# Opening of an AdaLN block: columns and own tokens on ScalarE, another order of two loads; gates in the last down weights; a square root on ScalarE

### What does this kernel compute?

```python
# x (2, 512, 256), 16 heads of 128; 64 experts of width 96, top 8
mod = (silu(c) @ wmod).reshape(B, 6, 1, 256)
sa, ca, ga, sb, cb, gb = mod[:, 0], ..., mod[:, 5]      # shift, scale, gate for attention; same for experts
ga, gb = clamp(ga), clamp(gb)                           # magnitude at least 0.25, sign kept
h = layernorm(x) * (1 + ca) + sa
x = x + ga * attention(h, Wqkv, Wout)
h = layernorm(x) * (1 + cb) + sb
top, selected = top_k(h @ gate_w, 8)
routing = softmax(top)
x = x + gb * sum_e routing_e * (silu(h @ gate_e) * (h @ up_e)) @ down_e
```

### Which lines change?

- The shift columns are computed first, into another PSUM bank than the scale columns; ScalarE instead of VectorE copies both and makes both halves of the own tokens' `h_own`.
- The load of the first query weights is issued ahead of the last 128 tokens.
- The matmuls on zeros go from 12 to 14, the warming ones ahead of the first query from 3 to 5.
- Second layernorm: `sqrt(var + eps)` on ScalarE and a reciprocal on VectorE, in place of an addition on VectorE and a power on GpSimd. Two small activations bring in the table of the square root and that of the exponential.
- The routing weights are normalised before the experts. GpSimd multiplies the down weights of the last two groups by the gate; those groups are summed in a bank of their own, and the other fourteen are gated and added to the residual meanwhile.

```diff
-WARM, WARM_QUERY = 12, 3
+WARM, WARM_QUERY = 14, 5
+FOLDED = 2
@@ sync
+            load_wq(0)
             sp.dma_start(x_rest[:, KT - 2, :], x_in[:, (KT - 1) * DIM:KT * DIM]).then_inc(x_last_loaded, 16)
-            load_wqk(0)
+            load_wk(0)
@@ gpsimd
-            layernorm_rstd(KT, KT + 1, 4)
+            pool.wait_ge(gates_done, 2)
+            pool.wait_ge(up_ready, EG - 2)
+            for n in range(EG - FOLDED, EG):
+                pool.wait_ge(down_loaded[n % PLACES], loads(n))
+                weights = down[n % PLACES][:].rearrange("p (k d) -> p k d", d=DIM)
+                nc.gpsimd.tensor_tensor(weights, weights, gates[:, 1:2, :].broadcast_to([P, FT, DIM]), ALU.mult).then_inc(down_gated, 1)
@@ scalar
+            act.wait_ge(shift_a_ready, 1)
+            nc.scalar.activation(cols_a[:, 0:DC, :], column_view(shift_bank, 1), ACT.Copy).then_inc(cols_a_done, 1)
+            act.wait_ge(scale_a_ready, 1)
+            nc.scalar.activation(cols_a[:, DC:2 * DC, :], column_view(scale_bank, 1), ACT.Identity,
+                                 bias=one_col[:, 0:1]).then_inc(cols_a_done, 1)
             act.wait_ge(cols_a_done, 2)
-            act.wait_ge(xt_own_ready, 2)
-            nc.scalar.activation(h_own[:, 1, :], bank[3][:, 0:P], ...)
+            for c in range(DC):
+                act.wait_ge(xt_own_ready, c + 1)
+                nc.scalar.activation(h_own[:, c, :], bank[2 + c][:, 0:P], ...).then_inc(h_own_done, 1)
...
+            nc.scalar.activation(std[:, 0:1], eps_col[:], ACT.Sqrt)
+            act.wait_ge(aggr_done, 4)
+            nc.scalar.activation(std[:, 1:2], mean_var[:, KT, 1:2], ACT.Sqrt, bias=eps_col[:, 0:1]).then_inc(std_done, 1)
...
+            nc.scalar.activation(std[:, 0:1], eps_col[:], ACT.Exp)
@@ vector
-            dve.wait_ge(cols_a_ready, 2)
-            ... both column copies and h_own[:, 0, :], between the statistics of the middle and the last tokens
...
-            token_variance(KT, KT + 1, 4)
+            nc.vector.bn_aggr(mean_var[:, KT, :], bn[:, KT, :]).then_inc(aggr_done, 1)
             nc.vector.tensor_copy(x1[:], out_bank[:, 0:DIM]).then_inc(x1_done, 1)
+            dve.wait_ge(std_done, 1)
+            nc.vector.reciprocal(rstd[:, KT:KT + 1], std[:, 1:2]).then_inc(rstd_done, 1)
...
+            nc.vector.tensor_scalar(routing[:], kept[:], kept_inv[:, 0:1], None, ALU.mult).then_inc(routing_done, 1)
...
-            dve.wait_ge(down_done, EG)
-            nc.vector.scalar_tensor_tensor(out=moe_gated[:], in0=down_bank[:, 0:DIM], scalar=kept_inv[:, 0:1], in1=gates[:, 1, :], ...)
+            dve.wait_ge(down_done, EG - FOLDED)
+            nc.vector.tensor_tensor(moe_gated[:], down_bank[:, 0:DIM], gates[:, 1, :], ALU.mult).then_inc(moe_gated_done, 1)
             dve.wait_ge(moe_gated_done, 1)
-            nc.vector.tensor_tensor(y[:], moe_gated[:], x1[:], ALU.add).then_inc(y_done, 1)
+            nc.vector.tensor_tensor(base[:], moe_gated[:], x1[:], ALU.add).then_inc(base_done, 1)
+            dve.wait_ge(down_done, EG)
+            nc.vector.tensor_tensor(y[:], tail_bank[:, 0:DIM], base[:], ALU.add).then_inc(y_done, 1)
@@ tensor
-            columns(head_bank, wmod_scale_a, 1, 1, wmod_scale_loaded, cols_a_ready)
-            columns(head_bank, wmod_shift_a, 0, 1, wmod_shift_loaded, cols_a_ready)
+            columns(shift_bank, wmod_shift_a, 1, wmod_shift_loaded, shift_a_ready)
+            columns(scale_bank, wmod_scale_a, 1, wmod_scale_loaded, scale_a_ready)
```

More of the change, by code:

```diff
@@ L112, in build_program @@
         rstd = sb(ctx, "rstd", [P, KT + 1])
+        one_col = sb(ctx, "one_col", [P, 1])
+        eps_col = sb(ctx, "eps_col", [P, 1])
+        std = sb(ctx, "std", [P, 2])
         we_hi = [sb(ctx, f"we_hi{i}", [P, GU_PARTS, PART], F32R) for i in range(EARLY)]
@@ L177, in build_program @@
         kept_inv = sb(ctx, "kept_inv", [P, 1])
+        routing = sb(ctx, "routing", [P, EXPERTS])
         silu_g = [sb(ctx, f"silu_g{i}", [P, GF]) for i in range(2)]
@@ L184, in build_program @@
         moe_gated = sb(ctx, "moe_gated", [P, DIM])
+        base = sb(ctx, "base", [P, DIM])
         y = sb(ctx, "y_sb", [P, DIM])
@@ L195, in build_program @@
         gate_bank, up_bank, ht_bank, down_bank, logit_bank = bank[0:2], bank[2:4], bank[4:6], bank[6], bank[7]
+        shift_bank, scale_bank = out_bank, head_bank
+        tail_bank = logit_bank
         cond_loaded, x_own_loaded = sem("cond_loaded"), sem("x_own_loaded")
@@ L206, in build_program @@
         ident_zeroed, ident_ready, silu_c_done = sem("ident_zeroed"), sem("ident_ready"), sem("silu_c_done")
-        cols_a_ready, cols_a_done = sem("cols_a_ready"), sem("cols_a_done")
+        shift_a_ready, scale_a_ready, cols_a_done = sem("shift_a_ready"), sem("scale_a_ready"), sem("cols_a_done")
+        one_ready, eps_ready, std_done = sem("one_ready"), sem("eps_ready"), sem("std_done")
         cols_b_ready, cols_b_done = sem("cols_b_ready"), sem("cols_b_done")
@@ L212, in build_program @@
         xt_ready = sem("xt_ready")
-        xt_own_ready, h_own_dve_done, h_own_act_done = sem("xt_own_ready"), sem("h_own_dve_done"), sem("h_own_act_done")
+        xt_own_ready, h_own_done = sem("xt_own_ready"), sem("h_own_done")
         keys_hi_done, keys_lo_done, xn_hi_done, xn_lo_done = sem("keys_hi_done"), sem("keys_lo_done"), sem("xn_hi_done"), sem("xn_lo_done")
@@ L233, in build_program @@
         ht_ready, ht_done, ht_lo_done, down_done = sem("ht_ready"), sem("ht_done"), sem("ht_lo_done"), sem("down_done")
-        moe_gated_done, y_done = sem("moe_gated_done"), sem("y_done")
+        moe_gated_done, base_done, y_done = sem("moe_gated_done"), sem("base_done"), sem("y_done")
+        routing_done, down_gated = sem("routing_done"), sem("down_gated")
         def loads(n):
@@ L259, in wait_low_down, with column_view @@
                 eng.wait_ge(late_down_lo_done, n - EARLY + 2)
+        def column_view(src, mods):
+            return src[:, 0:mods * DC * COL].rearrange("p (m r) -> p m r", r=COL)[:, :, 0:2]
         def wq_of(g, c, j):
@@ L416, in _ @@
             nc.gpsimd.memset(minus_half[:], -0.5).then_inc(half_ready, 1)
+            nc.gpsimd.memset(one_col[:], 1.0).then_inc(one_ready, 1)
+            nc.gpsimd.memset(eps_col[:], EPS).then_inc(eps_ready, 1)
             pool.wait_ge(ident_zeroed, 1)
@@ L537, in _ @@
             nc.scalar.activation(probe[:, 1:2], cond[:, 0:1], ACT.Exp)
+            act.wait_ge(shift_a_ready, 1)
+            nc.scalar.activation(cols_a[:, 0:DC, :], column_view(shift_bank, 1), ACT.Copy).then_inc(cols_a_done, 1)
+            act.wait_ge(one_ready, 1)
+            act.wait_ge(scale_a_ready, 1)
+            nc.scalar.activation(cols_a[:, DC:2 * DC, :], column_view(scale_bank, 1), ACT.Identity,
+                                 bias=one_col[:, 0:1]).then_inc(cols_a_done, 1)
             act.wait_ge(cols_a_done, 2)
-            act.wait_ge(xt_own_ready, 2)
-            nc.scalar.activation(h_own[:, 1, :], bank[3][:, 0:P], ACT.Identity, scale=cols_a[:, DC + 1, 0:1],
-                                 bias=cols_a[:, 1, 0:1]).then_inc(h_own_act_done, 1)
+            for c in range(DC):
+                act.wait_ge(xt_own_ready, c + 1)
+                nc.scalar.activation(h_own[:, c, :], bank[2 + c][:, 0:P], ACT.Identity, scale=cols_a[:, DC + c, 0:1],
+                                     bias=cols_a[:, c, 0:1]).then_inc(h_own_done, 1)
             q_copy(0)
@@ L599, in _ @@
                 o_high_half(half)
+            act.wait_ge(eps_ready, 1)
+            nc.scalar.activation(std[:, 0:1], eps_col[:], ACT.Sqrt)
+            act.wait_ge(aggr_done, 4)
+            nc.scalar.activation(std[:, 1:2], mean_var[:, KT, 1:2], ACT.Sqrt, bias=eps_col[:, 0:1]).then_inc(std_done, 1)
             act.wait_ge(cols_b_done, 2)
@@ L664, in low_down @@
                                         ALU.subtract).then_inc(late_down_lo_done, 1)
-            def column_view():
-                return head_bank[:, 0:2 * DC * COL].rearrange("p (m r) -> p m r", r=COL)[:, :, 0:2]
             def qk_low(g):
@@ L803, in _ @@
             token_stats(KT, KT + 1, lambda t: out_bank[:, 0:DIM])
-            token_variance(KT, KT + 1, 4)
+            dve.wait_ge(stats_done, KT + 1)
+            nc.vector.bn_aggr(mean_var[:, KT, :], bn[:, KT, :]).then_inc(aggr_done, 1)
             nc.vector.tensor_copy(x1[:], out_bank[:, 0:DIM]).then_inc(x1_done, 1)
+            dve.wait_ge(std_done, 1)
+            nc.vector.reciprocal(rstd[:, KT:KT + 1], std[:, 1:2]).then_inc(rstd_done, 1)
             dve.wait_ge(x1_done, 1)
@@ L808, in _ @@
             dve.wait_ge(cols_b_ready, 1)
-            both = column_view()
+            both = column_view(head_bank, 2)
             nc.vector.tensor_copy(cols_b[:, 0:DC, :], both[:, 0:DC, :]).then_inc(cols_b_done, 1)
@@ L836, in _ @@
             nc.vector.reciprocal(kept_inv[:], kept_sum[:]).then_inc(kept_inv_done, 1)
+            dve.wait_ge(kept_inv_done, 1)
```

(33 more changed lines are left out.)

### What does the profiler show before the change?

How to read it: one execution, slowest core, us unless ns; L and a number is a source line. 1 busy time by engine, 2 the same in 40 slices (tenths; PEclk the granted TensorE clock), 3 DMA queues, 4 the chain that set the end, 5 groups by cost and what they waited for, 6 DMA issues and landing times.

```text
span 160.2 us, 3227 instructions; the slowest of 8 cores (155.7 to 160.2 us)
## 1 busy us (share of the span) xinstructions
PE 153.1 (96%) x949; PEld 140.9 (88%) x949; DVE 96.4 (60%) x218; ACT 90.4 (56%) x160; POOL 62.8 (39%) x48
## 2 busy tenths in 40 slices
PE   6499999999999999999999999999999999999991
PEld 6499989888898888988898897999999999999980
DVE  1235544793236812478249946499999999973302
ACT  3401756478656678566778112797888757622220
POOL 1111046559999679999999301000000000000000
PEclk9956999999999999999999999999999999999999
DMA  4899989999995000399995005999999200000000
GB/s 66 243 319 346 253 285 307 301 330 317 330 323 242 4 2 0 115 290 285 297 323 232 5 4 133 311 266 304 346 341 393 79 0 0 0 4 0 0 0 33
DMA packets 8048, 29.76 MB, mean 186 GB/s; under 512 B 992, under 2 KB 1504, under 8 KB 7520
## 3 DMA queue, kind: packets, MB, share of 16 engines
q1 hardware_dynamic: 7744, 29.30, 57.1%
q10 hardware_dynamic: 288, 0.26, 0.8%
HBM read 29.43 MB, written 0.13 MB: 185 GB/s over the span
## 4 chain that ended last, share of the span: by engine, by line
PE 91%; DMA 4%; DVE 1%; issue 1%; POOLq 0%; ACTq 0%; DVEq 0%
PE bank L1145 7%; PE bank L1154 7%; PE bank L1146 7%; PE bank L1187 6%; PE bank L922 5%; PE bank L892 5%; PE bank L890 5%; PE bank L938 5%; PE bank L891 5%; PE bank L988 5%; PE bank L989 5%; PE bank L995 5%; PE bank L969 4%; DMA wmod_scale_a<-wmod 4%; PE bank L1011 3%; PE bank L1167 3%
## 5 line engine op out<-in xcount | busy, mean ns | idle before, releaser
L658 DVE TENSOR_TENSOR gu_lo<-gu,we_hi 128x768 fp32r<-128x768 f32 x24 | 26.3, 1108 | 0.0
L517 ACT ACTIVATE we_hi<-gu 128x768 fp32r<-128x768 f32 x32 | 25.3, 846 | 0.0
L1145 PE MATMUL bank<-we_hi,h_hi 128*128 128x384 f32 x64 | 23.3, 364 | 0.0
L1146 PE MATMUL bank<-gu_lo,h_hi 128*128 128x384 f32 x64 | 21.5, 336 | 0.0
L849 DVE SCALAR_TENSOR_TENSOR hidden<-bank,kept,silu_g 128x96 f32<-128x96 f32 x64 | 15.8, 316 | 7.7 <-PE bank L1154 6.4
L383 POOL TENSOR_TENSOR probs<-probs,row_inv 128x512 f32<-128x512 f32 x16 | 16.4, 1041 | 4.8 <-DVE row_inv L684 4.8
L1154 PE MATMUL bank<-we_hi,h_lo 128*128 128x384 f32 x64 | 16.5, 338 | 0.0
L472 ACT ACTIVATE probs<-bank,neg_max 128x512 f32<-128x512 f32 x16 | 11.0, 688 | 7.4 <-DVE neg_max L679 7.4
L688 DVE TENSOR_TENSOR pt_lo<-bank,pt_hi 128x512 fp32r<-128x512 f32 x16 | 10.7, 687 | 7.3 <-ACT pt_hi L480 7.2
L405 POOL TENSOR_TENSOR gu_lo<-gu,we_hi 128x768 fp32r<-128x768 f32 x8 | 14.5, 1835 | 0.0
L890 PE MATMUL bank<-keys_hi,qk_hi 128*128 128x512 f32 x32 | 13.8, 431 | 0.0
(11 more groups left out here) (128 smaller groups left out, 338.2 us busy)
## 6 DMA issues: line engine op xcount, KB each, us to landing
gu<-experts SPq DMA_DIRECT2D x16, 768.0 KB, 12.9
down<-experts SPq DMA_DIRECT2D x16, 384.0 KB, 13.5
wqk<-wqk SPq DMA_DIRECT2D x8, 512.0 KB, 9.5
wvo<-wvo SPq DMA_DIRECT2D x4, 1024.0 KB, 7.0
wmod_b<-wmod SPq DMA_DIRECT2D x1, 768.0 KB, 10.3
wmod_shift_a<-wmod SPq DMA_DIRECT2D x1, 256.0 KB, 6.2
wmod_scale_a<-wmod ACTq DMA_DIRECT2D x1, 256.0 KB, 6.4
x_rest<-x SPq DMA_DIRECT2D x1, 256.0 KB, 6.7
```

What stands on the lines that cost most here:

```text
L517: nc.scalar.activation(we_hi[n % EARLY][:, part, :], gu[n % PLACES][:, part, :], ACT.Copy).then_inc(we_hi_done[part], 1)
L658: nc.vector.tensor_tensor(gu_lo[n % PLACES][:, part, :], gu[n % PLACES][:, part, :], we_hi[n % EARLY][:, part, :].bitcast(F32), ALU.subtra ...
L1145: nc.tensor.matmul(bank_cols, h2_hi[:, c, :], we_hi[n % EARLY][:, part, cols], start=(c == 0), stop=False)
L1146: nc.tensor.matmul(bank_cols, h2_hi[:, c, :], gu_lo[n % PLACES][:, part, cols], start=False, stop=False)
```

### How fast was the old version?

| what | us |
|---|---|
| median of 3 runs | 161.58 (161.51 to 161.65) |
| the profiled execution's own time | 161.73 |
| its span on the slowest core (core 5) | 160.2 |
| spans of the 8 cores | 155.7 to 160.2 |
| TensorE matmul busy | 153.1 (96%) |
| VectorE, ScalarE, GpSimd busy | 96.4, 90.4, 62.8 |

### What was predicted before the run?

TensorE's own order was taken as the bound, busy for 96% of the span; 161.6 us minus 0.75 (second layernorm and end) minus 1.4 (opening) gave 159.4 us, between 157.9 and 161.3.

### Faster or slower?

New time over old: 0.9864, so faster.

| | before | after |
|---|---|---|
| median of 6 runs, us | 160.93 (159.62 to 161.65) | 158.5 (158.08 to 162.94) |
| ratio | | 0.9864, 95% interval 0.9816 to 0.9912 |
| the profiled execution's own time, us | 161.73 | 158.32 |
| its span on the slowest core, us | 160.2 (core 5) | 156.8 (core 7) |
| spans of the 8 cores, us | 155.7 to 160.2 | 155.5 to 156.8 |

The ratio leaves disturbed runs out, of which the 162.94 is one.

A forecast was written before the change was run, and what follows sets the result against it.

The forecast's parts named there:

- The clock: Opening: two more matmuls on zeros add about 0.45 us, shorten core 5's 2.19 us idle gap to about 1.7 us.
- The size of that term: Opening: up to 2.3 us if the clock stays up on most executions' worst core; about 1.4 us taken.
- the other parts: Second layernorm and end, with the normalised routing weights hidden behind ScalarE's table load: together minus 0.75 us.
- The extra matmuls ahead of the query: Opening: two extra matmuls ahead of the query cost 0.45 us on cores that do not wait for h_own.
- The order of the opening: Opening: columns moved off VectorE no longer wait for tokens, which helps cores waiting for h_own; no separate size given.
- Loading the last tokens later: Opening, in the slower case of 162.0 us: last tokens loaded later delay the keys by 0.3 us.
- The second layernorm: Second layernorm: TensorE's 0.22 us wait for normalised tokens counted as 0.2 us; further savings land behind column and gate matmuls.
- The end: Behind the last matmul: only one addition follows, so 0.55 us goes on every core; called the surest term.
- GpSimd's two multiplications: Ahead of the end: GpSimd, idle since the second layernorm, should fit its two multiplications; no size given.

### Why was the prediction right, and where a step of it missed?

**The outcome.** 159.4 us was predicted, in a range of 157.9 to 161.3; 158.5 us was measured, 0.9864 of the kernel before (0.9816 to 0.9912). The main cause of the gain is that TensorE's granted clock no longer falls from 2.4 to 1.2 GHz in the opening of the slowest core: in the profiled executions that core's opening got 2.63 us shorter, and of the 2.4 us between the medians about 1.7 us is the opening's. The second cause is a shorter path at the second layernorm and behind the last matmul, worth 0.78 us on every core.

**The clock.** The prediction said that the idle wait ahead of the columns had cost core 5 the clock, and that two more matmuls on zeros would shorten it. The traces bear out both. In the kernel before, TensorE idled 2.19 us on core 5 and 1.22 us on core 4, and both then ran at a granted clock of 0.50 (1.2 GHz), for 6.8 and 3.4 us; the six others, with waits of up to 1.33 us, did not. Core 5 in stretches of 2 us (stretch; length; busy time of matmuls, weight loads, VectorE, ScalarE and GpSimd; granted clock, DMA share, GB/s), then core 4 (start, us, engine, line, operation, idle before):

```profile
8.00:10.00 2.00, 1.94 (x9) 1.97 (x10) 1.04 (x5) 0.00 (x0) 0.00 (x0) 0.50 1.08 387
...
14.00:16.00 2.00, 2.00 (x17) 2.00 (x16) 0.55 (x2) 0.00 (x0) 0.22 (x1) 0.79 1.12 342
```

```profile
7.75 1.07 PE L901 MATMUL bank<-silu_c,wmod_scale_a 128*128 128x64 f32 x8 [1.22 <-DMA wmod_scale_a<-wmod]
8.67 1.24 PE L901 MATMUL bank<-silu_c,wmod_shift_a 128*128 128x64 f32 x8
...
10.12 1.49 PE L1066 MATMUL bank<-ident 128*128 128x128 f32 x6
```

From the start of the columns to the end of the first query (the start of the transposes behind it) core 5 took 7.71 us and core 4 6.21 us, where core 0, which did not fall, took 4.94 us. After the change the waits were 0 to 0.68 us and no core fell. With the counts of matmuls on empty data raised alone the median went from 167.73 to 165.93 us on one chip, and the spread of executions from 4.4 to 1.5 us. On that chip 14 of 28 mean clocks of cores 0 to 3 were at 0.938 or below with the kernel before, and none of 24 with the counts raised. On another chip 1 of 32 cores had a mean clock under 0.995 with the whole change, and 18 of 56 with the kernel before. As the metric is the slowest of eight cores, one fallen core sets it: in the profiled execution before, core 5 took 160.2 us, and the slowest core that did not fall 157.9 us.

The matmuls on zeros are not alone in this. The whole change with the old counts still took 165.45 us where the kernel before took 167.73. The eight traces, two for each row and eight cores in each, show how both parts work on the wait:

| matmuls on zeros | order of the opening | cores that waited over 1.2 us | cores that fell |
|---|---|---|---|
| 12 | old | 7 of 16 | 6 |
| 12 | new | 2 of 16 | 2 |
| 14 | old | 2 of 16 | 0 |
| 14 | new | 0 of 16 | 0 |

No core fell after a shorter wait. The new order helps because the shift weights landed before the scale weights on all 64 cores, in the median by 0.2 us; the longer row of matmuls on zeros helps because it ends later (5.13 us long in the median with 12, 5.37 us with 14). A trace is one execution, and landings differ between executions, so the rows show the direction, and how the microseconds split between counts and order is not settled. Which wait is enough is not settled either: 1.21 and 1.22 us were followed by a fall, 1.28, 1.33 and 1.41 us on other cores were not, and neither were waits of up to 2.02 us a little later, ahead of the first query. The Trainium skill, "TensorE: Matmul & The Clock Gate", section "HAM oscillation — how this bites in real kernels", says that a wait for a DMA can put TensorE back to its low clock; the trace agrees, with 2.19 us of waiting for a load on core 5.

**The size of that term** is the step that was mis-sized. The prediction took 1.4 us for the opening, with 2.3 us as the most it could give. In the profiled executions (161.73 and 158.32 us) the slowest core's opening got 2.63 us shorter; the medians, 2.4 us apart, leave about 1.7 us for it behind the 0.78 us of the other parts. It had expected a wait of still 1.7 us ahead of the columns, a fall on some executions, and a price for the matmuls ahead of the query. In place of the 1.7 us came at most 0.68 us. The most it could give was read as the distance from core 5 to core 7, the slowest that did not fall, as if core 7 stood at the floor; but core 7 had itself waited 1.58 us for `h_own`, and that wait went too. The 2.63 us is not the gain of every execution: the kernel before also had runs of 159.6 to 160.3 us. The time came 0.9 us below the forecast, most of it because the forecast was taken off a median of 161.58 us, where over six runs the kernel before measured 160.93 us; the forecast gain of 2.2 us stands beside a measured 2.4 us. That the other parts were put at 0.75 us and gave 0.78 us is partly luck, as one gave 0.1 us more and the other 0.07 us less.

**The extra matmuls ahead of the query** were to cost 0.45 us on cores that do not wait. This was wrong. With columns and both halves of `h_own` (the own tokens, scaled and shifted) on ScalarE, `h_own` lets the query start 1.40 us after those matmuls begin: with 3 of them TensorE waited 0.57 us for it, with 5 hardly 0.1 us. The two fill a wait and cost nothing there. Even with the old order the best case of the query's start moved only from 1.04 to 1.12 us after them. The two matmuls on zeros were not free: with them alone the median span of the cores that kept their clock was 157.4 us, against 157.05 us.

**The order of the opening** was expected to help the cores that wait for `h_own`. Half of this holds. Core 7 of the kernel before waited 1.58 us, because VectorE took the statistics of the middle tokens (landed at 9.3 us) before the columns; that wait is gone:

```profile
11.64 2.02 PE L922 MATMUL bank<-h_own,wqk 128*128 128x128 f32 x16 [1.58 <-ACT h_own L542]
```

But a core whose middle tokens were early had begun the query 1.04 us after the warming matmuls and now does so after 1.40 us, since ScalarE makes both halves itself, and on half the cores of one trace the query then waits 0.28 to 1.85 us for its weights, as three cores of the kernel before had (0.65 to 1.16 us), although those weights are now loaded earlier. The order alone measured 166.85 us against 167.73 on one chip, and left the clock falling on one core of its trace. That the shift weights land first is seen on every core; how much of the order's gain comes from it, and how much from `h_own`, was not isolated. Loading the last tokens later, which the prediction named as a risk of 0.3 us, came with a wait of 1.9 us for the keys on one core of one trace with the old counts.

**The second layernorm** was put at 0.2 us and gave 0.30 us. The prediction counted only the 0.22 us that TensorE was seen idle, and held anything beyond to be hidden behind the column and gate matmuls. That was wrong by 0.1 us: nothing was hidden. Before the change (core 5):

```profile
96.10 0.18 DVE L645 BATCH_NORM_AGGREGATE mean_var<-bn 128x2 f32<-128x6 f32 x1
...
97.03 0.65 PE L906 MATMUL bank<-wmod_b,silu_c 128*128 128x256 f32 x2
...
97.34 0.41 DVE L653 TENSOR_SCALAR xn<-x,mean_var,rstd 128x256 f32<-128x256 f32 x1 [0.47 <-POOL rstd L413]
```

From the start of the aggregation to that of the normalisation lay 1.24 us, and after the change 0.94 us (93.47 to 94.41 us); in both, the transposes begin 0.15 us after the normalised tokens are done. So the whole 0.30 us was on the path, although the profile shows no idle time ahead of the transposes after the change: they start 0.58 us after the gate matmul instead of 0.87 us, at 94.97 us, where its record ends at 95.04 us. The reload of the exponential's table hid, as argued: it ran from 96.20 to 97.48 us and the exponential waited for `shifted` until 98.13 us.

**The end** was put at 0.55 us and gave 0.48 us: the 0.59 us between the two last VectorE operations went, and TensorE's expert stretch became 0.1 us longer (56.31 to 56.41 us from the transposes to the last group of matmuls). The lengthening builds up in small steps from about 23 us after the transposes on; what causes it is open. GpSimd's two multiplications fit, as argued: they ended at 144.7 us, and the matmuls of the last two groups began at 151.4 us.

**Open.** Now and then a single core took 161.3 to 161.7 us at a mean clock of 0.988 or 0.989, in the kernel before and after the change alike, and with the 14 matmuls on zeros alone three cores took 160.1 to 160.8 us at such a clock; no trace caught one. Whether the two matmuls ahead of the query protect the clock as well was not separated: with 14 matmuls on zeros and the old 3, the kernel took 160.49 us against 161.84, but in four executions only.

### What carries over to other kernels?

Where the time is that of the slowest core, look at the granted clock core by core and by stretch: a fall that two cores of eight show sets the metric (161.73 us here, 158.32 us without it and with 0.78 us saved elsewhere), and a few matmuls on data that is there anyway, placed in the wait ahead of the first real ones, can take it away. Before moving work to another engine to free it of a wait, see which load lands next, as the wait may only change its name. Work that needs only early results, like a gate on weights or a residual, belongs ahead of the last matmul; read its gain as the distance between the starts of the operations behind it.

### What did the runs show of the hardware that was not expected?

On seven of the eight cores that fell in the traces, the clock fell some time after work had resumed, not in the idle wait: on core 4 of the kernel before, eight column pieces ran at full speed (1.07 us) after the wait of 1.22 us, the next eight took 1.24 us, and then it stood at 0.50. On the eighth, core 5 of that trace, after the longest wait of all (2.19 us), it was low from the first piece on (1.94 us for eight). With only the second layernorm and the end changed, core 3 was low for 6.8 us as well: its 16 query pieces took 3.76 us instead of 2.02 us, after a second wait of 0.57 us for weights.

The 12 matmuls on zeros, 24 pieces, took 4.30 to 5.46 us in otherwise equal openings, with 5.88 us as their end on core 5 and 6.93 us on core 7 of the same execution. An early end alone is not a long wait: core 3 ended at 5.81 us and went straight on, as its scale weights had landed 3.9 us after their issue, on core 5 only after 6.4 us.

A table load on ScalarE took 1.28 us here, and the next activation started 1.29 us after the load (96.20 to 97.49 us). The Trainium skill, "ScalarE: Activation LUTs", section "What ACT_TABLE_LOAD costs", gives 1283 ns for the load, with which this trace agrees, and a drain of about 1380 ns for each switch, which this trace shows neither between the activation before and the load (96.18 to 96.20 us) nor between the load and the next activation; here the measurement decides.
